# PEER loop: the turn as four full-width matmuls, six of eight low halves on GpSimd, the third quarter of the one-hots on VectorE

**Profile.** How to read it: one execution, slowest core, us unless ns; L and a number is a source line. 1 busy time by engine, 2 the same in 40 slices (tenths; PEclk the granted TensorE clock), 3 DMA queues, 4 the chain that set the end, 5 groups by cost and what they waited for, 6 DMA issues and landing times. The chain is left out here.

```text
span 2483.4 us, 76261 instructions; the slowest of 8 cores (2465.9 to 2483.4 us)
## 1 busy us (share of the span) xinstructions
PE 2198.9 (89%) x31178; PEld 1620.9 (65%) x31178; DVE 2106.8 (85%) x6816; ACT 1460.5 (59%) x2401; POOL 1113.6 (45%) x1200
## 2 busy tenths in 40 slices
PE   4389999999999999768999865999999979679996
PEld 3168888888888889634656552888888944333323
DVE  7799999999999998568998758899999656668855
ACT  4667777777777776446666434677776521127771
POOL 2576666666666667102434325566666300011110
PEclk8689999999999999878999976899999989879997
DMA  8412000000000000100000052000000010031101
GB/s 220 138 39 75 7 9 7 7 7 7 9 7 7 7 7 3 61 1 0 1 1 1 1 152 72 7 7 7 7 7 5 3 35 1 23 88 41 42 17 49
DMA packets 63725, 73.72 MB, mean 30 GB/s; under 512 B 30928, under 2 KB 55568, under 8 KB 61968
## 3 DMA queue, kind: packets, MB, share of 16 engines
q1 hardware_dynamic: 62536, 67.27, 9.2%
q10 hardware_dynamic: 840, 1.57, 0.2%
HBM read 49.64 MB, written 19.19 MB: 28 GB/s over the span
## 5 line engine op out<-in xcount | busy, mean ns | idle before, releaser
L578 POOL TENSOR_SCALAR peer0b_left<-peer0b_iota,peer0b_ixT 128x128 f16<-128x128 f16 x512 | 432.3, 863 | 215.7 <-PE peer0b_psA L677 215.7
L640 PE MATMUL peer0b_psO<-peer_yTp,peer_keyin 128*128 128x128 f16 x6144 | 388.4, 220 | 0.0
L657 PE MATMUL peer0b_psX<-peer_keyout,peer0b_GP 128*128 128x256 f16 x3072 | 377.0, 273 | 0.0
L640 PEld LDWEIGHTS peer0b_psO<-peer_yTp,peer_keyin 128*128 128x128 f16 x6144 | 356.5, 98 | 19.1 <-issue 0.2
L657 PEld LDWEIGHTS peer0b_psX<-peer_keyout,peer0b_GP 128*128 128x128 f16 x3072 | 288.8, 98 | 31.7
L578 POOL TENSOR_SCALAR peer1b_left<-peer1b_iota,peer1b_ixT 128x128 f16<-128x128 f16 x256 | 216.2, 863 | 104.6 <-PE peer1b_psA L677 104.6
L736 ACT ACTIVATE peer0b_psO<-peer0b_psO 128x512 f32<-128x512 f32 x256 | 149.2, 583 | 169.5 <-PE peer0b_psO L640 168.3
L742 ACT ACTIVATE peer0b_GP<-peer0b_psO 128x512 f16<-128x512 f32 x256 | 152.5, 596 | 86.8 <-DVE peer0b_psO L829 85.2
L640 PE MATMUL peer1b_psO<-peer_yTp,peer_keyin 128*128 128x128 f16 x3072 | 197.4, 222 | 0.0
L829 DVE TENSOR_TENSOR peer0b_psO<-peer0b_psO,peer0b_A 128x512 f32<-128x512 f32 x256 | 176.8, 691 | 17.6 <-ACT peer0b_psO L736 13.7
L657 PE MATMUL peer1b_psX<-peer_keyout,peer1b_GP 128*128 128x256 f16 x1536 | 191.5, 276 | 0.0
(11 more groups left out here) (437 smaller groups left out, 4706.9 us busy)
## 6 DMA issues: line engine op xcount, KB each, us to landing
peer_yTp<-yT_scratch SPq DMA_DIRECT2D x48, 128.0 KB, 2.1
all_x<-in_x SPq DMA_DIRECT2D x4, 1024.0 KB, 14.6
peer0a_raw<-in_key_inT SPq DMA_DIRECT2D x16, 256.0 KB, 3.8
yT_scratch<-peer0a_yTh SPq DMA_DIRECT2D x16, 256.0 KB, 4.6
peer0b_raw_out<-in_key_out SPq DMA_DIRECT2D x16, 256.0 KB, 3.1
keys_scratch<-peer_keyin SPq DMA_DIRECT2D x2, 2048.0 KB, 8.2
keys_scratch<-peer_keyout SPq DMA_DIRECT2D x2, 2048.0 KB, 8.0
peer_keyin<-keys_scratch SPq DMA_DIRECT2D x2, 2048.0 KB, 14.2
```

What stands on the lines that cost most here:

```text
L578: ins = pool.tensor_scalar(left[:, 1, n, :], iota128[:], ixT[:, v % 2, n:n + 1], None, ALU.is_equal)
L640: mm = pe.matmul(bank(t, g)[:, j * P:(j + 1) * P], keyin[:, kp, at:at + P], yTp[:, t % RT, yp, h, :], start=(j == 0 and h == 0 and n == 0) ...
L657: mm = pe.matmul(psX[:, t % 2, 0:D], GP[:, g % RING, gp, j * P:(j + 1) * P], keyout[:, kp, jj * D:(jj + 1) * D], start=(jj == 0 and n == 0 ...
```

**Timings so far.**

| | before |
|---|---|
| median of 3 runs | 2486.87 us |
| lowest run | 2486.34 us |
| the profiled execution's own time | 2485.15 us |
| its span, slowest core (all cores) | 2483.4 us (2465.9 to 2483.4) |
| TensorE (matmuls) busy | 2198.9 us, 89% |
| VectorE busy | 2106.8 us, 85% |
| ScalarE busy | 1460.5 us, 59% |
| GpSimd busy | 1113.6 us, 45% |

**Computes.**

```python
x = x + 0.5 * peer(layernorm(x)); x = x + attn0(layernorm(x)); x = x + 0.5 * peer(layernorm(x))
x = x + 0.5 * moe(layernorm(x));  x = x + attn1(layernorm(x)); x = x + 0.5 * moe(layernorm(x))

def peer(x):                                  # h=8 heads, nk=64, ne=4096 experts, d=256
    sim = einsum('pbnhd,hkpd->pbnhk', q, keys)
    sx, sy, ix, iy = top 8 of each half
    scores, idx = top 8 of the 64 sums        # idx = ix * 64 + iy: 64 experts per token
    o = gelu(einsum('bnd,bnhkd->bnhk', x, key_in[idx])) * softmax(scores)
    return einsum('bnhk,bnhkd->bnd', o, key_out[idx])
```

**Patch.**

- `turn`: before, eight matmuls, each from a 64-column block of `cat` into one half of the partitions. After, `cat` holds every value twice side by side (128 columns) and four matmuls write all 128 partitions. VectorE writes the doubled `cat`: three of its operations now write 128 columns, and one operation is added.
- The third quarter of `left`: before, GpSimd makes it with sixteen operations of 128 columns from `ixT`, which ScalarE copies. After, VectorE makes it with one operation like the other three quarters, at the end of a step, and `ixT` is gone.
- The low halves: before, VectorE makes all eight per step from the product in PSUM. After, for groups 2 to 7 the product goes to one of three float32 buffers in SBUF and GpSimd makes the low half from there; groups 0 and 1 stay as they were. `experts` of the group three later then waits for the product of those groups, not for their low half.

```diff
-            cat = b.sb("cat", [P, NC, HK], F16)
-            ixT = b.sb("ixT", [P, 2, MQ])
+            cat = b.sb("cat", [P, NC, 2, HK], F16)
+            POOL_LOWS = (2, 3, 4, 5, 6, 7)
+            PRODS = 3
+            prod = b.sb("prod", [P, PRODS, JG * P])
+            def product_of(t, g):
+                return prod[:, (pool_lows(t, g) - 1) % PRODS, :] if g in POOL_LOWS else bank(t, g)
...  GpSimd
-                    def third_lefts(v):
-                        pool.wait_ge(catT_ready, v + 1)
-                        wait_count(pool, built, NB * (v - 1) + 3)
-                        for n in range(MQ):
-                            ins = pool.tensor_scalar(left[:, 1, n, :], iota128[:], ixT[:, v % 2, n:n + 1],
-                                                     None, ALU.is_equal)
-                        ins.then_inc(third_left_ready, 1)
+                    def low(t, g):
+                        pool.wait_ge(high_ready, NG * t + g + 1)
+                        pool.tensor_tensor(GP[:, g % RING, 1, :], product_of(t, g), GP[:, g % RING, 0, :], ALU.subtract
+                                           ).then_inc(pool_low_ready, 1)
...
-                            if g == 4 and has(t + 2):
-                                third_lefts(t + 2)
+                            if g in POOL_LOWS and has(t):
+                                low(t, g)
...  TensorE
-                        wait_count(pe, low_ready, NG * t + g + 1 - BANKS)
+                            if bg in POOL_LOWS:
+                                pe.wait_ge(prod_ready, before + 1)
+                            else:
+                                pe.wait_ge(low_ready, own_lows(bt, bg))
...
-                            for s in range(2):
-                                mm = pe.matmul(psS[64 * s:64 * s + 64, n * P:(n + 1) * P], cat[:, n, :], ident16[:],
-                                               start=(n == 0), stop=True, skip_group_check=True)
+                            mm = pe.matmul(psS[:, n * P:(n + 1) * P], cat[:, n].rearrange("p s k -> p (s k)"), ident16[:],
+                                           start=(n == 0), stop=True, skip_group_check=True)
...  ScalarE
-                        act.activation(GP[:, g % RING, 0, :], bank(t, g), ACT.Copy).then_inc(high_ready, 1)
+                        act.activation(GP[:, g % RING, 0, :], product_of(t, g), ACT.Copy).then_inc(high_ready, 1)
...
-                        act.activation(ixT[rows, v % 2, :], src[:, 0, HM:HM + MQ], ACT.Copy)
...  VectorE
+                        if g in POOL_LOWS:
+                            wait_count(dve, pool_low_ready, pool_lows(t, g) - PRODS)
-                        dve.tensor_tensor(bank(t, g), bank(t, g),
+                        dve.tensor_tensor(product_of(t, g), bank(t, g),
...
-                        for out in (wt[:], cat[:, 2, :]):
+                        for s in range(2):
                             ins = dve.scalar_tensor_tensor(
-                                out=out.rearrange("p (k h) -> p k h", h=H), in0=ex[:], scalar=WS,
+                                out=cat[:, 2, s].rearrange("p (k h) -> p k h", h=H), in0=ex[:], scalar=WS,
...
-                            if has(t):
+                            if has(t) and g not in POOL_LOWS:
                                 low(t, g)
...
+                            if g == 7 and has(v):
+                                left_hot(v, 2)
```

More of the change, by code:

```diff
@@ L497, in peer_ffn @@
             GP = b.sb("GP", [P, RING, 2, JG * P], F16)
+            POOL_LOWS = (2, 3, 4, 5, 6, 7)
+            OURS = NG - len(POOL_LOWS)
+            PRODS = 3
+            prod = b.sb("prod", [P, PRODS, JG * P])
             BANKS = 3
@@ L512, in peer_ffn @@
             cat_ready, cat_turned, catT_ready = b.sem("cat_ready"), b.sem("cat_turned"), b.sem("catT_ready")
-            left_ready, third_left_ready, eq_ready, right_ready, built, A_ready = (
-                b.sem(n) for n in ("left_ready", "third_left_ready", "eq_ready", "right_ready", "built", "A_ready"))
+            left_ready, eq_ready, right_ready, built, A_ready = (
+                b.sem(n) for n in ("left_ready", "eq_ready", "right_ready", "built", "A_ready"))
             o_done, gelu_done, prod_ready, high_ready, prod_used, x_added = (
                 b.sem(n) for n in ("o_done", "gelu_done", "prod_ready", "high_ready", "prod_used", "x_added"))
-            low_ready = b.sem("low_ready")
+            low_ready, pool_low_ready = b.sem("low_ready"), b.sem("pool_low_ready")
             consts = b.sem("consts")
@@ L537, in bank, with pool_lows, own_lows @@
                 return psO[:, (NG * t + g) % BANKS, :]
+            def pool_lows(t, g):
+                return len(POOL_LOWS) * t + sum(k <= g for k in POOL_LOWS)
+            def own_lows(t, g):
+                return NG * t + g + 1 - pool_lows(t, g)
+            def product_of(t, g):
+                return prod[:, (pool_lows(t, g) - 1) % PRODS, :] if g in POOL_LOWS else bank(t, g)
             with nc.Block() as block:
@@ L633, in experts @@
                             pe.wait_ge(keys_there, 16 * len(KEYS))
-                        wait_count(pe, low_ready, NG * t + g + 1 - BANKS)
+                        before = NG * t + g - BANKS
+                        if before >= 0:
+                            bt, bg = divmod(before, NG)
+                            if bg in POOL_LOWS:
+                                pe.wait_ge(prod_ready, before + 1)
+                            else:
+                                pe.wait_ge(low_ready, own_lows(bt, bg))
                         for j in range(JG):
@@ L645, in combine @@
                     def combine(t, g):
-                        pe.wait_ge(low_ready, NG * t + g + 1)
+                        if g in POOL_LOWS:
+                            pe.wait_ge(pool_low_ready, pool_lows(t, g))
+                        else:
+                            pe.wait_ge(low_ready, own_lows(t, g))
                         if t == 0 and g == 0 and SPLIT_KEYS:
@@ L664, in build @@
                         h = q // (NB // 2)
[L665 to L668, removed]
+                        pe.wait_ge(left_ready, NB * v + q + 1)
                         pe.wait_ge(right_ready, 2 * v + h + 1)
@@ L750, in copy_cat @@
                             wait_count(act, right_ready, 2 * v - 2)
-                            wait_count(act, left_ready, (NB - 1) * (v - 1))
-                            wait_count(act, third_left_ready, v - 1)
-                        act.activation(ixT[rows, v % 2, :], src[:, 0, HM:HM + MQ], ACT.Copy)
+                            wait_count(act, left_ready, NB * (v - 1))
                         ins = act.activation(catT[rows, v % 2, :, :, :],
@@ L967, in weights @@
                         wait_count(dve, cat_turned, u)
-                        for out in (wt[:], cat[:, 2, :]):
+                        dve.scalar_tensor_tensor(
+                            out=wt[:].rearrange("p (k h) -> p k h", h=H), in0=ex[:], scalar=WS,
+                            in1=inv[:].unsqueeze(1).broadcast_to([P, K, H]), op0=ALU.mult, op1=ALU.mult)
+                        for s in range(2):
                             ins = dve.scalar_tensor_tensor(
-                                out=out.rearrange("p (k h) -> p k h", h=H), in0=ex[:], scalar=WS,
+                                out=cat[:, 2, s].rearrange("p (k h) -> p k h", h=H), in0=ex[:], scalar=WS,
                                 in1=inv[:].unsqueeze(1).broadcast_to([P, K, H]), op0=ALU.mult, op1=ALU.mult)
@@ L976, in indices @@
                         dve.wait_ge(upper_ready, u + 1)
-                        dve.scalar_tensor_tensor(out=cat[:, 0, :], in0=ixy[:, 0, :], scalar=2.0, in1=upper[:],
+                        twice = lambda ap: ap.unsqueeze(1).broadcast_to([P, 2, HK])
+                        dve.scalar_tensor_tensor(out=cat[:, 0], in0=twice(ixy[:, 0, :]), scalar=2.0, in1=twice(upper[:]),
                                                  op0=ALU.mult, op1=ALU.add)
-                        dve.scalar_tensor_tensor(out=cat[:, 1, :], in0=upper[:], scalar=-float(NJ), in1=ixy[:, 1, :],
-                                                 op0=ALU.mult, op1=ALU.add)
+                        dve.scalar_tensor_tensor(out=cat[:, 1], in0=twice(upper[:]), scalar=-float(NJ),
+                                                 in1=twice(ixy[:, 1, :]), op0=ALU.mult, op1=ALU.add)
                     def low_weights(u):
                         dve.wait_ge(wt_ready, u + 1)
-                        dve.tensor_tensor(cat[:, 3, :], wt[:], cat[:, 2, :], ALU.subtract).then_inc(cat_ready, 1)
+                        dve.tensor_tensor(cat[:, 3], wt[:].unsqueeze(1).broadcast_to([P, 2, HK]), cat[:, 2], ALU.subtract
+                                          ).then_inc(cat_ready, 1)
                     def add_x(t):
```

**Outcome.** Change in run time: +3.9%.

| | before | after |
|---|---|---|
| median of 10 runs each | 2493.84 us | 2579.85 us |
| ratio, 95% interval | | 1.0386 (1.0344 to 1.0428) |
| span of the profiled execution, slowest core | 2483.4 us | 2581.9 us |
| TensorE busy | 2198.9 us | 2225.8 us |
| VectorE busy | 2106.8 us | 2157.6 us |

The kernel became 3.9% slower. Each set of ten holds some runs in which one die was held at a lower clock; the ratio leaves them out, so it is not the quotient of the two medians. VectorE was to get less work and is busy 51 us longer over the whole span.

What follows compares the result with a forecast made beforehand. The prediction took TensorE to bound the loop: 7 us from the turn over 48 steps and 2 us from small waits, pipeline filling about cancelling, gave 2487 - 9 = 2478 us, range 2452 to 2492.

Steps and rivals of the forecast that it cites:

- TensorE bounds the loop, VectorE is off the path.: Loop step of 28.28 us: TensorE sets it, waiting only 0.9 us for VectorE over 830 us, so VectorE keeps up.
- VectorE has 2.3 us less per step.: VectorE per step: loses six low halves, 4.1 us, gains a one-hot quarter, 1.26 us, and small operations, 0.5 us.
- GpSimd has room, and a low half is needed only three groups later.: GpSimd per step: loses 13.5 us of small operations, gains 6.4 us of low halves, each needed about 10 us later.
- the 1.07 us of the estimate: One GpSimd low half, taken from its nearest row, a float32 operation of the same 512 columns: 1.07 us.
- the way to slower that the prediction named: GpSimd's low halves and VectorE's float16 operations disturb each other in SBUF; late low halves cost TensorE 1.2 us per step: 2545 us.
- The quarter counted as work alone: One-hot quarter on VectorE: 1.26 us more per step, counted in VectorE's work and taken as off the path.
- The turn: TensorE's turn of 0.4 us halves: at most 0.2 us per step, 0.15 on the path, 7 us over 48 steps.
- The gain of 9 us that the sum gave: Whole kernel: 7 us from the turn plus 2 us from small waits taken away, 2487 to 2478 us.
- a rival: In the loop, full VectorE holds the pace: up to 2.3 us per step, 110 us, come back, 2377 us; chance 0.1.

**Why the prediction was wrong.**

The main cause of the slowdown (ratio 1.0386, 1.0344 to 1.0428): GpSimd's low halves, which read and write SBUF, hold up VectorE's SBUF operations that start beside them. In each step of the loop five VectorE operations became 0.4 to 1.0 us longer, 4.2 us together, which is as much as the six low halves that VectorE gave away. With the 1.2 us one-hot quarter added, VectorE's busy time rose from 27.95 to 29.50 us per step, and TensorE, which had next to no margin toward it, waits 2.0 us per step. The step grew from 28.28 to 30.7 us. With GpSimd's low halves cut to 32 of their 512 columns (the rest left out) it was 29.02 us and the kernel took 2506.5 us (ratio 1.0109). With all low halves back on VectorE those operations had their old lengths, and the step was 29.45 us.

- **"TensorE bounds the loop, VectorE is off the path."** For the kernel before this was half of the truth: both engines were level. In 830 us TensorE was listed with 0.9 us of waiting for VectorE, and on this the prediction took VectorE off the path. But TensorE's similarities wait for a copy of ScalarE that seeds their PSUM bank, and ScalarE makes it behind the high half of VectorE's product of group 2. In 20 of 27 steps before they started 0.14 us after the seed's end, the same lag as in the changed kernel, where TensorE stands idle for 2.0 us ahead of them. So they went as soon as the seed let them, at most 0.07 us later than TensorE could have (once 0.3 us), too short for the list of waits. From the product of group 7 to that of group 2 of the next step VectorE works without a gap: that stretch was 9.95 us before and 11.61 us after, and a step at full clock grew by 1.9 us.
- **"VectorE has 2.3 us less per step."** This is the step that failed: the prediction took VectorE's work per step as six low halves less (4.1 us) and one quarter and some small operations more (1.8 us). It has 1.55 us more. Removed and added operations were counted at their old lengths, and the neighbours of the new GpSimd work were taken as unchanged. With GpSimd's low halves cut to 32 of 512 columns (the rest left out), VectorE's busy time was 25.75 us per step, near the 25.6 that the sum implied, and the kernel took 2506.5 us (ratio 1.0109). The Trainium skill, SBUF — State Buffer, section "Who interferes with whom", states that a VectorE instruction with two SBUF inputs contends with a GpSimd instruction that reads SBUF, and that the contention is an exclusive lock. The trace agrees: the one-hot quarter took 1.21 us when it started outside a low half and 2.18 us when it started inside one.
- **"GpSimd has room, and a low half is needed only three groups later."** True as far as it goes. A low half took 1.51 us in the mean instead of the 1.07 us of the estimate, GpSimd was busy less than half of the step, and neither TensorE nor VectorE was seen to wait for one. So the way to slower that the prediction named, low halves that come late and cost TensorE 1.2 us per step (2545 us), was not the way it went; disturbance in SBUF was named, but its price was put on late low halves and not on VectorE's own operations.
- **The quarter counted as work alone.** The prediction added the one-hot quarter to VectorE's sum and did not ask where in the step it stands. It adds 1.2 us to VectorE's gapless stretch at the end of the step. With the low halves cut as above but the quarter in place, TensorE still waited 0.83 us per step; with the quarter also made four groups later the wait vanished, the step was 28.06 us and the kernel took 2468.5 us (ratio 0.9954). Moving the quarter alone gave 2545.6 us (ratio 1.0272), because VectorE was still 29.36 us busy of 29.93.
- **Undoing the offload.** With all low halves back on VectorE and the rest of the change kept, the kernel took 2533.7 us (ratio 1.0223): the quarter and the doubled small operations alone cost 1.2 us per step, and the offload, meant to pay for them, cost 1.3 us more, the clock's share below among them. The Trainium skill, Perfetto Trace Analysis, section "Optimizing Scalar/DVE Operations", says of GpSimd and VectorE that "offloading operations between those two might not help"; here it did harm.
- **The clock was not in the sum.** After two waits of 2.0 us at full clock, the third was followed by matmuls at half of it: in every third step the similarities and experts behind the wait ran slow (the similarities' six matmuls 2.36 us instead of 1.46; mean granted clock of the step 0.95), 1.66 us more, 0.55 us per step, about a fifth of the loss. In the variants whose waits were 0.7 to 1.3 us the mean granted clock was 1.00 over 150 to 1000 us. That the longer wait is what lowers the clock is not shown beyond this pattern. Besides, two of the eight cores, the slowest among them, ran their first full steps at a granted clock of 0.81, in 32.6 us each; this is 3 to 5 of the 98 us.
- **The turn.** 0.15 us per step was forecast, and 0.21 us came (28.28 to 28.07 us) once TensorE no longer waited. The gain of 9 us that the sum gave is near what the kernel without the two causes shows (most of GpSimd's low halves left out, the quarter moved): 10.7 us, 2468.5 against 2479.2. But that kernel does less work than the change, so this does not bear the sum out. The change as made took 2579.9.

The prediction also gave a chance of 0.1 to a rival: that the full VectorE holds the pace, through delays too short to show as waits, and that the change would gain up to 110 us. It was right on the delays and wrong in its sign, as VectorE got more work and not less. With ScalarE's second copy and seed issued ahead of the high half of group 2, so that the similarities hang on the product of group 1 instead, the kernel took 2515.3 us (ratio 1.0183), TensorE still waited 0.7 us per step and VectorE was busy 29.10 of 29.20 us.

**What to carry to other kernels.**

Before work is moved from VectorE to GpSimd, look at what VectorE runs beside it: operations that read two SBUF tensors can wait for a whole GpSimd instruction, and that may cost as much as was moved. When two engines are both above 98% busy, measure the margin on the chain between them, not only the waits: take the lag from the releaser's end to the waiter's start, and compare it with the lag where the waiter plainly stands idle. Here both were 0.14 us in most steps, so there was no margin, and VectorE was on the path as soon as it grew. And when an operation is added to a full engine, find its gapless stretch first and put it where that engine idles.

**What was not expected of the hardware.**

- The hold-up is mutual and seems to go by whole instructions: GpSimd's low half took 1.15 us when alone and 2.21 us when it started just behind a VectorE one-hot quarter; VectorE's 64-column comparison (168 ns before), queued behind that low half with one input only, took 1135 ns. A reciprocal that started inside a low half kept its 0.20 us. In the kernel before, sixteen short GpSimd operations per step (597 ns at least, 1939 ns at most) lay beside the same VectorE operations, and there mostly GpSimd paid: VectorE's quarter stayed between 1207 and 1348 ns.
- With 32 columns instead of 512, a GpSimd low half took 244 ns in half of the cases and up to 1037 ns in the others, 507 ns in the mean, with VectorE's quarter at 1229 ns. So GpSimd paid beside VectorE's operations, and VectorE hardly did.
- A regular TensorE wait of 2.0 us in a step of 30.2 us was followed by a lower clock in every third step, over 22 steps of the first block: in the 2.2 us behind one such wait (594.73 to 596.89 us) the mean granted clock was 0.59.
